# Reordering VectorE's division and ScalarE's roundings inside one turn of an attention loop

## The diff under test

Three orders change. VectorE divides sequence s - 6 ahead of the first maximum of sequence s - 3, where it stood behind that maximum; for the turns of the last two sequences it stays behind. ScalarE rounds tile 5 ahead of tile 3, and the order in which the roundings are counted follows. ScalarE writes the keys' high part behind exponential 1, ahead of exponential 2 and the rounding of tile 1, where it stood behind both. No operation is added or removed.

```diff
-        ROUNDED = (1, 2, 0, 4, 3, 5)
+        ROUNDED = (1, 2, 0, 4, 5, 3)
...
                 if live(s - 5, looped):
+                    leading(s - 5, 5)
                     leading(s - 5, 3)
-                    leading(s - 5, 5)
                 if live(s - 4, looped):
                     exponent(s - 4, 0)
                     exponent(s - 4, 1)
-                if live(s - 4, looped):
-                    exponent(s - 4, 2)
-                    leading(s - 4, 1)
                 b = s
                 if live(b, looped) and b >= OPENED:
                     key_lead(b, o, w, looped)
                 if live(s - 4, looped):
+                    exponent(s - 4, 2)
+                    leading(s - 4, 1)
                     exponent(s - 4, 3)
...
                 for u in range(8):
+                    if u == 0 and live(s - 6, looped) and not at_end(s - 5, looped):
+                        divide(s - 6)
                     if u < SU and live(s - 3, looped):
                         maxima(s - 3, u)
...
-                    if u == 0 and live(s - 6, looped):
+                    if u == 0 and live(s - 6, looped) and at_end(s - 5, looped):
                         divide(s - 6)
```

## What the kernel has to compute

```python
# x: 32 sequences of 256 rows of 128; 8 heads in 2 groups share 2 latent keys and values of width 32
xn = layernorm(x)
q = (xn @ wq).reshape(B, T, 2, 4, 128)
k = einsum('bkhl,ld->bkhd', (xn @ wk_down), wk_up)
v = einsum('bkhl,ld->bkhd', (xn @ wv_down), wv_up)
scores = where(causal, einsum('bqhrd,bkhd->bhrqk', q, k) * 128 ** -0.5, finfo.min)
s = einsum('bhrqk,bkhd->bqhrd', softmax(scores), v).reshape(B, T, 1024) @ wo
sel = argmax(softmax(gelu(xn[:, -1] @ Wp1 + bp1) @ Wp2 + bp2))   # one of 8 experts per sequence
h = gelu(xn @ W1[sel] + b1[sel])
g = silu(xn + 0.3 * ((h @ W2[sel] + b2[sel]) @ Wo + bo))
out = x + s * g
```

## The kernel as it stood

| | |
|---|---|
| time, median of 3 runs | 406.18 us (405.98 to 407.67) |
| the profiled execution: time, span | 407.25 us, 405.5 us |
| granted TensorE clock, mean | 0.983 |
| TensorE busy (matmul) | 376.2 us, 93% of the span |
| VectorE busy | 333.8 us, 82% |
| ScalarE busy | 318.7 us, 79% |
| GpSimd busy | 286.9 us, 71% |
| TensorE's share of the chain that ended last | 74% |

### Profiler output for the unedited kernel

How to read it: one execution, slowest core, us unless ns; L and a number is a source line. 1 busy time by engine, 2 the same in 40 slices (tenths; PEclk the granted TensorE clock), 3 DMA queues, 4 the chain that set the end, 5 groups by cost and what they waited for, 6 DMA issues and landing times.

```text
span 405.5 us, 15079 instructions
## 1 busy us (share of the span) xinstructions
PE 376.2 (93%) x4786; PEld 316.4 (78%) x4786; DVE 333.8 (82%) x857; ACT 318.7 (79%) x719; POOL 286.9 (71%) x367
## 2 busy tenths in 40 slices
PE   5999799999976999999999999999999999999664
PEld 1888799999954688788888888888888888877444
DVE  3549999999686888888889988889979998888562
ACT  1347588788747899898999989999899989988670
POOL 4226566777305688788888888888888888888550
PEclk9889999999999999999999999999999999999988
DMA  8435345555433333334352343433433334332101
GB/s 243 146 117 178 128 164 183 188 183 190 128 82 89 88 95 80 87 87 120 76 130 85 88 114 93 109 85 88 119 104 92 92 87 124 92 99 77 51 6 53
DMA packets 50971, 45.05 MB, mean 111 GB/s; under 512 B 5955, under 2 KB 40564, under 8 KB 50932
## 3 DMA queue, kind: packets, MB, share of 16 engines
q1 hardware_dynamic: 47666, 42.39, 37.2%
q10 hardware_dynamic: 3266, 2.16, 1.9%
HBM read 11.80 MB, written 4.19 MB: 39 GB/s over the span
## 4 chain that ended last, share of the span: by engine, by line
PE 74%; DVE 8%; ACT 5%; issue 4%; SPq 3%; DMA 3%; POOL 2%; ACTq 0%; DVEq 0%; POOLq 0%
PE bank L1182 9%; PE bank L1052 6%; PE bank L1165 6%; PE bank L1209 6%; PE bank L1030 6%; PE bank L1184 5%; PE bank L1233 4%; PE bank L1235 4%; PE bank L1234 4%; PE bank L1157 3%; PE bank L1210 3%; PE bank L1213 3%; PE bank L1040 3%; ACT big L624 2%; PE bank L978 2%
## 5 line engine op out<-in xcount | busy, mean ns | idle before, releaser
L499 POOL TENSOR_TENSOR big<-big 128x512 f16<-128x512 f32 x124 | 151.0, 1218 | 36.4 <-ACT big L624 23.0
L899 DVE TENSOR_REDUCE neg_max<-bank 128x2 f32<-128x512 f32 (+1 forms) x192 | 130.4, 683 | 13.7 <-PE bank L1184 12.1
L615 ACT ACTIVATE big<-bank 128x512 f32<-128x512 f32 x192 | 108.0, 587 | 27.6 <-PE bank L1210 21.8
L624 ACT CAST big<-big 128x512 f16<-128x512 f32 x192 | 111.4, 615 | 0.0
L1182 PE MATMUL bank<-k_stack,q_stack 96*128 96x128 f16 (+1 forms) x512 | 72.4, 245 | 5.5 <-DVE neg_max L899 2.9
L1233 PEld LDWEIGHTS bank<-v_w,big 128*128 128x128 f16 x768 | 60.7, 96 | 15.9 <-issue 7.3
L1233 PE MATMUL bank<-v_w,big 128*128 128x33 f16 x768 | 64.7, 178 | 7.3 <-DVE xn L913 5.0
L1235 PE MATMUL bank<-v_w,big 128*128 128x33 f16 x768 | 64.6, 178 | 0.0
L1234 PE MATMUL bank<-v_w,big 128*128 128x32 f16 x768 | 64.6, 178 | 0.0
L892 DVE TENSOR_TENSOR big<-big 128x512 f16<-128x512 f32 x68 | 55.1, 813 | 8.3 <-ACT big L624 6.3
L1234 PEld LDWEIGHTS bank<-v_w,big 128*128 128x128 f16 x768 | 59.4, 96 | 0.9
(11 more groups left out here) (171 smaller groups left out, 782.4 us busy)
## 6 DMA issues: line engine op xcount, KB each, us to landing
big<-big SPq DMA_DIRECT2D x32, 321.0 KB, 2.7
q_stack<-q_hi SPq DMA_DIRECT2D x64, 128.0 KB, 2.6
x_in<-L_attn_x SPq DMA_DIRECT2D x32, 128.0 KB, 2.2
q_stack<-q_lo SPq DMA_DIRECT2D x64, 64.0 KB, 2.2
x_in<-L_attn_x SPq DMA_DIRECT2D x16, 256.0 KB, 2.8
out<-zth SPq DMA_DIRECT2D x15, 256.0 KB, 2.9
v_w<-v_all SPq DMA_DIRECT2D x16, 132.0 KB, 2.1
k_stack<-k_parts SPq DMA_DIRECT2D x30, 64.0 KB, 2.1
```

The lines of the kernel that those rows point to most:

```text
L499: nc.gpsimd.tensor_tensor(p_lo[:, b % 2, t, :], probs[:, t, :], p_hi[:, b % 2, t, :], ALU.subtract).then_inc(lo_rest, 1)
L615: nc.scalar.activation(probs[:, t, :], bank[4 + t % 2][:, :], ACT.Exp).then_inc(exp_ok, 1)
L624: nc.scalar.copy(p_hi[:, b % 2, t, :], probs[:, t, :]).then_inc(p_hi_ok, 1)
L899: nc.vector.tensor_reduce(neg_max[:, b % 2, blk, R * g + heads.start:R * g + heads.stop], bank[2 + u % 2][:, :].rearrange("p (h k) -> p h ...
```

## On the chip

The kernel now needs 0.51% less time.

The changed kernel takes 404.84 us (median of 15 runs, 401.25 to 414.87) beside 407.67 us for the kernel before in the same rounds (404.97 to 414.81): ratio 0.9949, interval 0.9924 to 0.9974. The ratio leaves out launches that a low granted clock made clearly longer, so it isn't the quotient of the two medians, and for the same reason the rows of after come from a second profiled execution, 403.07 us with a span of 401.3 us at a mean granted clock of 0.986 (0.983 in the profile before), the first having taken 411.5 us at 0.962.

A forecast was written before the change was run, and what follows sets the result against it. The prediction took TensorE's products to bound the steady turn. From 406.2 us it took 0.8 us, 0.5 us at the end and 0.3 us in the steady stretch, giving 405.4 us, range 403.8 to 406.7.

The forecast's parts named there:

- TensorE's products set the steady turn: Steady attention loop: TensorE is busy 173.58 of 175 us, so reordering can win at most its 1.42 us of idle time.
- the division ahead of the first maximum would be absorbed: Steady turn: first maximum ends near 246.53 instead of 245.92 us, still about 0.5 us before the third score at 247.02.
- VectorE's wait for the keys' high part: Steady turn: VectorE's 0.66 us wait; the high part comes one exponential and one rounding earlier.
- The feared loss: Some 28 turns: division waits for the last weighted products, costing the slack and 0.3 us more each; 414.6 us; slower chance 0.08.
- 0.3 us from the steady stretch: Steady attention turns: estimated gain of 0.3 us out of TensorE's 1.42 us of idle time there.
- 0.5 us from the end: Last 35 us, TensorE busy only 22.63: estimated gain of 0.5 us from GpSimd beginning its last remainder sooner.
- the border that was drawn: Whole kernel time: 0.5% separated faster (chance 0.16) from about equal (0.76); slower by over 0.5% had 0.08.

## Looking back

### Why the prediction was right, and where its sum was not

**The main cause.** The change made the kernel about half a per cent faster (ratio 0.9949, interval 0.9924 to 0.9974), and what does it, as far as the runs can tell, is the new order of the two roundings (tile 5 ahead of tile 3) in the last two sequences. With that order there alone the ratio to the kernel before was 0.9958 (0.9921 to 0.9994); with it everywhere else and the old order at the end it was 0.9993 (0.9960 to 1.0026); the division alone gave 1.0021 and the keys' high part alone 1.0010, both with 1 inside their intervals. The prediction, 405.4 us within 403.8 to 406.7, held the measured 404.84 us.

**How it works.** In the last turn TensorE waits for VectorE's last two remainders, and these wait for GpSimd, whose last operations (a remainder, then an addition) run beside them. In the kernel before, GpSimd's remainder ended at 394.24 us and its addition at 395.37 us; VectorE's two remainders, 0.68 us each alone, took 1.24 and 1.21 us and ended at 394.79 and 395.92 us, each 0.55 us behind one of the two. With tile 5 rounded first, GpSimd begins its remainder about 0.45 us earlier against VectorE's pair, the first of the pair takes 0.79 us, and the pair 1.93 us instead of 2.37 us; it still ends 0.55 us behind GpSimd's addition. The last division follows 3.16 to 3.21 us after the pair's start in the four profiles with the new order at the end, and 3.66 to 3.79 us in the four with the old one. That GpSimd is the cause is read from these times; no run took its operations away. The Trainium skill has a rule that fits in "SBUF — State Buffer", section "Who interferes with whom": a VectorE instruction with two SBUF inputs contends with a GpSimd instruction that reads SBUF. The same section of the Trainium skill calls the ports that the two engines share an exclusive lock. The trace agrees with both: the two engines' operations end in turn, 0.55 us a remainder and 0.58 us the addition.

**The steps that held.** That TensorE's products set the steady turn, so that a reordering of VectorE and ScalarE could win little there, was right: TensorE was busy for 173.58 of 175 us before and 173.30 after. That the division ahead of the first maximum would be absorbed was right in its numbers too: the first maximum was predicted to end about 0.5 us ahead of the third score, and it ended 0.45 us ahead of it. VectorE's wait for the keys' high part (12.7 us in 175 us) went away as foreseen; when that part alone was changed it came back as a wait for TensorE's scores, 21.4 us instead of 6.3 us. The feared loss, a division that holds up the maxima by 0.3 us in each turn, didn't come.

**The terms that were mis-sized.** The sum had 0.3 us from the steady stretch and 0.5 us from the end. The first was too large: over eighteen steady turns the kernel took 150.84 us instead of 150.98 us, and the keys' high part gives that difference (150.74 us when it alone was moved). The second was right for what it named (3.66 - 3.19 = 0.47 us), but the end gave more than that: by the ratio about 2 us for the whole change, 1.7 us for the order at the end alone. So the step that was mis-sized is the gain at the end. The sum had no term for the products behind the last division, as if their length were fixed. It is not: that last stretch took 7.3 to 7.4 us at a granted clock of 0.94, 8.3 us at 0.87 to 0.89, and 9.6 to 9.7 us at 0.50. The granted clock of 0.90 over the last 35 us stood in the profile before, and the prediction gave it no term. That the time came within 0.6 us of the forecast is partly luck: as a ratio the forecast was 0.998, outside the measured interval, and 0.9949 of the 406.18 us that the sum started from is 404.1 us.

**What the rest is.** This stays open; the best reading of the remaining 1.2 to 1.5 us is TensorE's clock, and it is argued. For the order at the end alone the interval even allows that 0.47 us is all there is; for the whole change it does not (its upper end, 0.9974, is 1.1 us). In the profile before, the granted clock falls to 0.50 (1.2 GHz) at about 385.5 and 395.7 us, behind waits of 2.57 and 2.43 us that end at 383.97 and 393.07 us. Ahead of the last weighted products TensorE waits 1.36 us with the old order and 0.91 us with the new one in the profiles where the products before ran at a clock of 1.00; where they ran at 0.50 it waits 0.80 to 0.96 us and 0.35 to 0.36 us. When 23 products that nobody reads were put into the waits of the last three turns, the mean granted clock of the timed launches rose from 0.979 to 0.994 with either order; the old order then took 0.9921 of the time of the kernel before, the new one 0.9944, so the advantage of the new order could no longer be measured. This speaks for the clock in the waits as a whole, not for the 0.47 us by themselves: two of four profiles with the new order still ended at 0.50, as did two of four with the old, and the mean granted clock of the launches was 0.978 with the new order at the end alone and 0.976 for the kernel before, no more apart than chance allows. The Trainium skill, "TensorE: Matmul & The Clock Gate", Part 1 ("The HAM clock gate"), has it that the low clock is the default and that activity releases it. The filled waits agree where the order is the old one: the clock was 1.00 from the last row of maxima to the end where the kernel before had 0.87, 0.79 and 0.89 in the three stretches up to the pair, up to the last division and behind it. With the new order it still fell once, to 0.87 over the first of them.

**The chances.** The measured half per cent lies on the border that was drawn, faster by 0.51%. The prediction put 0.16 on faster by over 0.5%, which was low for a kernel in which TensorE is busy for only 13.6 of the last 24.9 us.

### What to carry to other kernels

In a kernel whose steady turns are bound by TensorE, look for the gain of a reordering in the turns where the pipeline drains: order there by what the last product waits for, and see which two engines run side by side on SBUF operands, since each may end only behind the other (here 1.93 or 2.37 us for two operations of 0.68 us). And price the end by its granted clock: the same last stretch was 7.4 or 9.6 us long, and products that do nothing, put into TensorE's waits, gave 0.8% with the old order, no less than the whole change as far as the intervals tell.

### What the runs showed of the hardware that was not expected

- VectorE's remainders and GpSimd's operations on SBUF go in turn at the end, each engine stretched by the other: a remainder of the last pair takes 0.78 to 1.36 us instead of 0.68 and ends 0.55 us behind the GpSimd operation, and GpSimd's addition takes 1.17 us instead of 0.73 us.
- The last stretch, 20 products behind the last division, varies by 2.3 us (7.34 to 9.69 us) with the granted clock (0.94 to 0.50) in eight profiles; the same kernel, the changed one, had 7.37 and 9.62 us. Yet this isn't the main part of the spread of a kernel's times: with the waits filled, the mean granted clocks were 0.987 to 1.000 and the times still ran from 401.2 to 406.9 us.
- Some turns near the head of the attention loop take 9.3 to 9.6 us instead of 8.3 to 8.5, in some executions and not in others: turns 2 and 6 in the profile before, 2, 6 and 8 in the first profile after, only 6 in the second, none with the division alone. TensorE then waits up to 1.5 us for stacked queries to land. The first nine turns took 74.05 to 77.93 us in ten profiles, the eighteen after them 150.74 to 151.01 us. A single trace of this kernel can't show a gain of 1 us; turns have to be compared one by one.
